# Value products four heads wide, part of ScalarE's work on GpSimd or dropped, and a new step order in a two-layer transformer kernel

## What was changed

The value products pvw and pvf take 4 heads in one step, 4 steps a batch in place of 8, and the buffer prob has 4 slots in place of 3. The square ahead of the norms (norm) and the high parts of kinds 2 and 3 (high 0 and 1) are made on GpSimd, not on ScalarE. The parts of the row maxima of all 4 head groups share one set of 32 rows, so that mT is 128 x 256 and not 128 x 1024; a selecting matrix pickb takes the place of the ones. In layer 1 the product of the query and key weights (wqk1) and that of the value and output weights (wvo1) are made once ahead of the loop; a batch projects one 128-wide tile for the scores and one for the values, and the step w1 and the copies of o1T and of k go. The row sums of layer 1's softmax come out of a column of ones in v1 and not from an accumulator read. hqT is copied in one piece for each half. SCHEDULE is laid anew, with some lags changed. The core of the diff:

```diff
+HIGH_ON_POOL = (0, 1)
...
-    ("table", 0, -1), ("wln", 0, -1), ("c", 1, 0), ("sq", 0, 0), ("fadd", 0, -1), ("pvf", 7, -1), ("oF", 0, -1),
-    ("m", 4, 0), ("wexp", 0, -1), ("ln0", 0, 1), ("experts", 0, 0), ("wln", 1, -1), ("c", 2, 0), ("c", 3, 0),
...
-    ("pvf", 6, 0), ("down", 0, -2), ("mul", 2, 0), ("arctan", 1, 0), ("p1T", 0, -1), ("choose", 4, 1), ("mul", 3, 0),
-    ("arctan", 2, 0), ("gu", 1, -1), ("arctan", 3, 0), ("choose", 5, 1), ("hmul", 1, -1),
+    ("table", 0, -1), ("c", 2, 0), ("s1", 0, -2), ("wln", 0, -1), ("fadd", 0, -1), ("finf", 0, -1), ("wln", 1, -1),
+    ("quanth", 1, -2), ("wexp", 0, -1), ("s1e", 0, -2), ("c", 3, 0), ("wexp", 1, -1), ("wln", 2, -1), ("wexp", 2, -1),
...
+    ("arctan", 3, 0),
 ]
 LAG = {(s, a): lag for s, a, lag in SCHEDULE}
...
-        mstk = sb("mstk", [P, NT, HEADS, FULL_GROUP], BF16)
-        mT = sb("mT", [P, 4, T], BF16)
+        mstk = sb("mstk", [P, NT, 4, FULL_GROUP], BF16)
+        mT = sb("mT", [P, T], BF16)
+        pick = sb("pick", [P, 8])
+        pickb = sb("pickb", [P, 4, P], BF16)
         oCs = sb("oCs", [P, 2, T])
...
-        SETUP_USES = len(TRANSPOSES) + len(BIAS_ROWS)
+        PRODUCTS = [(wload[:, 4, :], wload[:, 5, :], wqk1[:, :]), (wload[:, 6, :], wout1T[:, :], wvo1[:, :])]
...
@@ -506,17 +517,33 @@
                     pool.wait_ge(s_x[p], due(s_x[p], b, LANDED[p]))
                     pool.wait_ge(s_x1, due(s_x1, b - 2))
                     nc.gpsimd.tensor_tensor(acc[:, p, :, :], xt[:, p, :, :], bc(bob[:, :], 1, NT), ALU.add).then_inc(s_acc0, 1)
+                if stage == "norm":
+                    pool.wait_ge(s_nsum, due(s_nsum, b - 1))
+                    pool.wait_ge(s_qkc, due(s_qkc, b))
+                    cos = qk[:, 0:2, :, :, :].rearrange("p k j h d -> p (k j h) d")
+                    nc.gpsimd.tensor_tensor(qsq[:, :, :], cos, cos, ALU.mult).then_inc(s_qsq, 1)
                 if stage == "unit":

                     pool.wait_ge(s_nnr, due(s_nnr, b))
                     pool.wait_ge(s_qkc, due(s_qkc, b))
                     cos = qk[:, 0:2, :, :, :].rearrange("p k j h d -> p (k j h) d")
                     nc.gpsimd.tensor_tensor(cos, cos, bc(rn[:, :], 2, HD), ALU.mult).then_inc(s_stkq, 1)
-                if stage == "stack":
+                if stage == "high" and arg in HIGH_ON_POOL:

                     kind = KINDS[arg]
                     src, hi, lo = stack_parts(kind)
-                    pool.wait_ge(s_stk1, due(s_stk1, b, arg + 1))
+                    pool.wait_ge(s_qkf, due(s_qkf, b))
+                    pool.wait_ge(s_stkTp, due(s_stkTp, b - 1, arg + 1))
+                    one = unity[:, :].unsqueeze(2).unsqueeze(3).broadcast_to([P, NT * HEADS, 2, HD])
+                    nc.gpsimd.tensor_tensor(hi, src, one, ALU.mult).then_inc(s_stk1p, 1)
+                if stage == "stack":
+
+                    kind = KINDS[arg]
+                    src, hi, lo = stack_parts(kind)
+                    if arg in HIGH_ON_POOL:
+                        pool.wait_ge(s_stk1p, due(s_stk1p, b, HIGH_ON_POOL.index(arg) + 1))
+                    else:
+                        pool.wait_ge(s_stk1, due(s_stk1, b, arg + 1 - len(HIGH_ON_POOL)))
                     nc.gpsimd.tensor_tensor(lo, src, hi, ALU.subtract).then_inc(s_stk, 1)
                 if stage == "fadd":
...
-                    activate(qsq[:, :, :], qk[:, 0:2, :, :, :].rearrange("p k j h d -> p (k j h) d"),
-                             ACT.Square).then_inc(s_qsq, 1)
                 if stage == "guess":
                     act.wait_ge(s_nsum, due(s_nsum, b))
                     act.wait_ge(s_stkq, due(s_stkq, b - 1))
...
+                if stage == "high" and arg not in HIGH_ON_POOL:
...
                     act.wait_ge(s_e, due(s_e, b - 1))
-                    activate(mT[:, :, :], bankb[k], ACT.Copy).then_inc(s_mT, 1)
...
-                    activate(prob[:, arg % 3, :], psS[:, slot, :, :, :].rearrange("p a k q -> p (a k q)"), ACT.Exp,
+                    act.wait_ge(s_pvf, due(s_pvf, b, arg // 2 - 1))
+                    activate(prob[:, arg % 4, :], psS[:, slot, :, :, :].rearrange("p a k q -> p (a k q)"), ACT.Exp,
...
                     act.wait_ge(s_s1p, due(s_s1p, b - 1))
-                    activate(qk1T[:, :, :].rearrange("p k t -> p (k t)"), bank[:, :], ACT.Copy).then_inc(s_qk1T, 1)
...
-                                 accum_out=sum1[:, j:j + 1]).then_inc(s_p1, 1)
+                        activate(p1[:, blocks, :], p1[:, blocks, :], ACT.Exp, bias=nm1[:, j:j + 1]).then_inc(s_p1, 1)
                 if stage == "p1T":
                     bank, k = misc_bank(stage, 0, 0)
                     act.wait_ge(s_p1Tp, due(s_p1Tp, b))
...
-                if stage == "o1":
-                    bank, k = misc_bank(stage, 0, 0)
-                    act.wait_ge(s_o1p, due(s_o1p, b))
-                    act.wait_ge(s_w1p, due(s_w1p, b - 1))
-                    activate(o1T[:, :], bank[:, 0:T], ACT.Copy).then_inc(s_o1T, 1)
...
                     bank, k = misc_bank(stage, j, 0)
                     act.wait_ge(s_hTp, due(s_hTp, b, j + 1))
                     act.wait_ge(s_dnp, due(s_dnp, b - 1))
-                    activate(hqT[:, j, 0:NCH - 1, :].rearrange("p c q -> p (c q)"), bank[:, 0:(NCH - 1) * P],
-                             ACT.Copy).then_inc(s_hT, 1)
...
                     link = chained(dve, s_mparts, b)
-                    link(nc.vector.tensor_copy(mstk[:, :, :, 0], nmax[:, :, :]))
-                    link(nc.vector.tensor_tensor(nres[:, :, :], nmax[:, :, :], mstk[:, :, :, 0], ALU.subtract))
-                    link(nc.vector.tensor_copy(mstk[:, :, :, 1], nres[:, :, :]))
-                    link(nc.vector.tensor_tensor(mstk[:, :, :, 2], nres[:, :, :], mstk[:, :, :, 1], ALU.subtract), False)
+                    def part(c):
+                        return mstk[:, :, :, 0:16].rearrange("p j h (g c) -> p j g h c", c=4)[:, :, :, :, c]
+
+                    top_score = nmax[:, :, :].rearrange("p j (g h) -> p j g h", h=4)
+                    rest = nres[:, :, :].rearrange("p j (g h) -> p j g h", h=4)
+                    link(nc.vector.tensor_copy(part(0), top_score))
+                    link(nc.vector.tensor_tensor(rest, top_score, part(0), ALU.subtract))
+                    link(nc.vector.tensor_copy(part(1), rest))
...
                     nc.vector.tensor_reduce(nm1[:, 1:2], p1[:, 1:3, :], AX.XY, ALU.max, negate=True).then_inc(s_nm1, 1)
-                if stage == "rs1":
-                    dve.wait_ge(s_p1, due(s_p1, b))
-                    dve.wait_ge(s_x2, due(s_x2, b - 1))
...
                     fp4(dve, xn1[:, :, :].rearrange("p j d -> p (j d)"), xq1[:, :, :].rearrange("p j d -> p (j d)"),
                         (qxa, qxr, qxe), s_qx, b, arg)
-                if stage == "w1":
-                    bank, k = misc_bank(stage, 0, 0)
-                    dve.wait_ge(s_w1p, due(s_w1p, b))
+                if stage == "o1":
+                    bank, k = misc_bank(stage, 0, 0)
+                    o = bank[:, 0:NT * (D + 1)].rearrange("p (j d) -> p j d", j=NT)
+                    dve.wait_ge(s_o1p, due(s_o1p, b))
+                    dve.wait_ge(s_x2, due(s_x2, b - 1))
+                    nc.vector.reciprocal(rs1[:, :], o[:, :, D]).then_inc(s_rs1, 1)
                     dve.wait_ge(s_rs1, due(s_rs1, b))
                     dve.wait_ge(s_y, due(s_y, b - 1))
                     for j in range(NT):
-                        nc.vector.scalar_tensor_tensor(x2[:, j, :], bank[:, j * D:(j + 1) * D], rs1[:, j:j + 1], x1[:, j, :],
...
-                    for g in range(4):
-                        for j in range(NT):
-                            ins = transpose(bankb[k][:, g, j * P:(j + 1) * P], cols[:, j, g, :], identb[:, :])
+                    cols = mstk[:, :, :, :].rearrange("p j h c -> p j (h c)")
+                    for j in range(NT):
+                        ins = transpose(bankb[k][:, 0, j * P:(j + 1) * P], cols[:, j, :], identb[:, :])
                     ins.then_inc(s_mTp, 1)
                 if stage == "e":

...
-                            ins = mm(psS[:, slot, a, kt, :], onesb[rows(hh), :], mT[rows(hh), g, :], start=False, stop=True)
+                            ins = mm(psS[:, slot, a, kt, :], pickb[rows(hh), g, :], mT[rows(hh), :], start=False, stop=True)
                     ins.then_inc(s_e, 1)
...
                 if stage == "pvf":
-                    pv(arg, prob[:, arg % 3, :], vf, s_prob, arg + 1, s_pvf, b, p)
+                    pv(arg, prob[:, 2 * (arg % 2):2 * (arg % 2) + 2, :].rearrange("p u c -> p (u c)"), vf, s_prob, 2 * arg + 2, s_pvf,
+                       b, p)
                 if stage == "pvw":
                     pe.wait_ge(s_qkc, due(s_qkc, b))
-                    pv(arg, curve[:, p, arg * UC:(arg + 1) * UC], vc, s_pow, arg // 2 + 1, s_pvc, b, p)
+                    pv(arg, curve[:, p, 2 * arg * UC:2 * (arg + 1) * UC], vc, s_pow, arg + 1, s_pvc, b, p)
```

(82 more changed lines are left out.)

105 lines of the change are left out of this document (47 added, 58 removed).

## What the kernel has to compute

```python
# layer 0, xn = layernorm(x); 16 heads of 8 features
Q, K = l2norm(heads(Wq)), l2norm(heads(Wk)); V = heads(Wv)
cos_sim = clip(einsum('bhtd,bhsd->bhts', Q, K), -0.999, 0.999)
W = maximum(1.0 - arccos(cos_sim) / pi, EPS) ** 16
W = W / (sum(W, axis=-1, keepdims=True) + EPS)
attn_a = einsum('bhts,bhsd->bhtd', W, V) @ Wo.T + bo
attn_b = softmax(q @ k.T / sqrt(8)) @ v              # 16 heads, with biases
moe = sum over the top 2 of 8 experts of gate * (xn @ W_experts[e] + b_experts[e])
x = x + attn_a + attn_b + moe
# layer 1, xn = layernorm(x); one head of 128 features, causal
q, k, v = split(xn @ w_qkv.T)
attn_1 = softmax(causal(q @ k.T / sqrt(128))) @ v @ w_out.T
h = silu(fp4(xn) @ fp4(w_gate).T) * (fp4(xn) @ fp4(w_up).T)   # 352 wide
x = x + attn_1 + fp4(h) @ fp4(w_down).T
```

## Baseline

| | us | share of the span |
|---|---|---|
| time, median of 3 | 2045.9 | |
| profiled execution, its own time | 2050.03 | |
| its span | 2048.2 | |
| ScalarE (ACT) busy | 1875.9 | 92% |
| VectorE (DVE) busy | 1790.3 | 87% |
| TensorE (PE) busy | 1625.1 | 79% |
| GpSimd (POOL) busy | 1062.5 | 52% |

### One profiled run, no edit

One profiled execution on the slowest core, in us unless ns is written; L12 is line 12 of the kernel. 1 busy time (PEld: TensorE's weight loads), 2 busy tenths in 40 slices (PEclk: granted clock), 3 DMA queues, 4 the chain that ended last, 5 costly groups with the idle time before them and its releaser, 6 DMA issues.

```text
span 2048.2 us, 39684 instructions
## 1 busy us (share of the span) xinstructions
PE 1625.1 (79%) x12405; PEld 796.0 (39%) x12405; DVE 1790.3 (87%) x4071; ACT 1875.9 (92%) x2144; POOL 1062.5 (52%) x448
## 2 busy tenths in 40 slices
PE   2678788888888888888888888888888888887865
PEld 1233444433444443344444334444433444443433
DVE  5778989999998999999899999989999998998844
ACT  2399999999999999999999999999999999999991
POOL 1455555456555545655554565555456555545520
PEclk9979999999999999999999999999999999999875
DMA  1000000000000000000000000000000000000000
GB/s 41 4 4 1 6 6 0 5 6 5 6 5 6 0 5 6 5 6 5 6 0 5 6 5 6 5 6 0 5 6 5 6 5 6 0 5 7 4 4 6
DMA packets 21059, 11.21 MB, mean 5 GB/s; under 512 B 1431, under 2 KB 20953, under 8 KB 20956
## 3 DMA queue, kind: packets, MB, share of 16 engines
q1 hardware_dynamic: 20956, 10.20, 1.7%
HBM read 6.00 MB, written 4.19 MB: 5 GB/s over the span
## 4 chain that ended last, share of the span: by engine, by line
ACT 40%; DVE 23%; issue 22%; PE 13%; POOL 1%; DVEq 1%; ACTq 1%; SPq 0%; DMA 0%; POOLq 0%
ACT curve L532 21%; ACT root L532 7%; ACT prob L532 3%; PE psM L1167 3%; DVE nmax L858 3%; DVE curve L848 3%; PE psM L1004 2%; ACT L563 2%; ACT L636 1%; PE psV L1199 1%; DVE h L421 1%; ACT hqT L532 1%; POOL qk L514 1%; PE psM L1151 1%; DVE hqT L417 1%
## 5 line engine op out<-in xcount | busy, mean ns | idle before, releaser
L532 ACT ACTIVATE curve<-curve 128x2048 f32<-128x2048 f32 x384 | 717.7, 1902 | 4.8 <-POOL curve L503 3.4
L500 POOL TENSOR_TENSOR root<-curve 128x2048 f32<-128x2048 f32 x128 | 460.1, 3600 | 426.1 <-DVE curve L852 425.9
L532 ACT ACTIVATE root<-root 128x2048 f32<-128x2048 f32 x256 | 484.4, 1905 | 8.1 <-POOL root L500 7.8
L503 POOL TENSOR_TENSOR curve<-curve,root 128x2048 f32<-128x2048 f32 x64 | 348.8, 5452 | 93.3 <-ACT root L532 93.3
L852 DVE TENSOR_SCALAR curve<-psS 128x1024 f32<-128x1024 f32 x256 | 306.0, 1216 | 25.3 <-PE psS L1035 19.1
L858 DVE TENSOR_REDUCE nmax<-psS 128x4 f32<-128x1024 f32 x256 | 308.8, 1214 | 7.2 <-PE psS L1044 6.9
L1199 PE MATMUL psV<-prob,vf 128*32 128x256 f32 x2048 | 270.8, 425 | 3.9 <-ACT prob L532 0.6
L532 ACT ACTIVATE prob<-psS 128x1024 f32<-128x1024 f32 x256 | 261.3, 1021 | 11.8 <-PE psS L1065 11.0
L1199 PE MATMUL psV<-curve,vc 128*32 128x256 f32 x2048 | 225.4, 408 | 40.0 <-ACT curve L532 36.3
L520 POOL TENSOR_TENSOR stk<-qk,stk 128x512 f16<-128x512 f32 x128 | 168.4, 1325 | 155.3 <-ACT stk L532 155.3
L848 DVE TENSOR_TENSOR curve<-curve,root 128x2048 f32<-128x2048 f32 x64 | 177.7, 2777 | 5.6 <-ACT root L532 5.6
(11 more groups left out here) (190 smaller groups left out, 2856.9 us busy)
## 6 DMA issues: line engine op xcount, KB each, us to landing
xt<-in_L_attn_x SPq DMA_DIRECT2D x32, 128.0 KB, 2.2
out<-yo SPq DMA_DIRECT2D x32, 128.0 KB, 1.8
we<-in_L_ffn_W_experts SPq DMA_DIRECT2D x1, 512.0 KB
curve<-in_L_attn_w_qkv SPq DMA_DIRECT2D x1, 192.0 KB
curve<-in_L_ffn_w_down SPq DMA_DIRECT2D x1, 176.0 KB
curve<-in_L_ffn_w_gate SPq DMA_DIRECT2D x2, 64.0 KB
curve<-in_L_ffn_w_up SPq DMA_DIRECT2D x2, 64.0 KB
curve<-in_L_ffn_W_qkv SPq DMA_DIRECT2D x1, 128.0 KB
```

The lines of the kernel that those rows point to most:

```text
L500: nc.gpsimd.tensor_tensor(root[:, two], curve[:, p, two], curve[:, p, two], ALU.mult).then_inc(s_sq, 1)
L503: nc.gpsimd.tensor_tensor(curve[:, p, two], curve[:, p, two], root[:, two], ALU.mult).then_inc(s_half[0], 1)
L532: return nc.scalar.activation(out, in_, func, **kw)
```

## Expected

ScalarE was taken to bound the steady stage at 60.0 us per batch; relieved to VectorE's level plus 2 us of waiting, a batch takes 57.1, 2.9 less, 90 us over some 31 batches: 2046 - 90 = 1956 us, 8 in 10 between 1915 and 2005.

## On the chip

The kernel now needs 2.2% less time.

The changed kernel takes 2003.18 us, the median of 4 runs (2000.86 to 2003.76), the kernel before on the same chip 2047.32 us. The ratio is 0.9777, with a 95% interval of 0.9765 to 0.9789: 44 us faster, where 90 were forecast.

A forecast was written before the change was run, and what follows sets the result against it.

The forecast's parts named there:

- ScalarE's relief: Steady stage: casts, square, accumulator reads and copies leave ScalarE, 3.3 us per batch plus about 0.35, down to 54.7 us.
- VectorE level with it: Steady stage: VectorE loses and gains almost nothing, stays near 54.9 us per batch, level with ScalarE's 54.7.
- The waiting of two level engines: Steady stage: ScalarE and VectorE wait for each other 2 us per batch, where ScalarE had 1.7 alone; batch about 57.1.
- GpSimd colliding with VectorE as the way to the other side: Steady stage: GpSimd's 4 us more costs VectorE as much, plus 1.5 us waiting: 60.4 us per batch, kernel 2060; slower: 0.06.
- Filling and draining to stay: Start and end of the kernel: 2046 - 32 x 60 = 126 us beside the batches, unchanged.

## Afterwards

### Why the prediction was half right

**ScalarE's relief: right.** The prediction took 3.3 us per batch off ScalarE, and 0.35 for smaller copies, down to 54.7 us. Measured over the steady batches (the mean of 20, between the starts of VectorE's 7th and 27th addition for the output) it went from 58.2 to 55.0 us.

**VectorE level with it: right in the mean.** Forecast 54.9 us per batch, measured 55.26, of which 1.1 are a hold that is told below; GpSimd was to reach 37 and has 37.04. TensorE went from 49.4 to 44.95 us, mostly in the value products.

**The waiting of two level engines: the step that failed.** The prediction allowed 2 us of mutual waiting on top of 54.9 and so had a batch of 57.1 us (the two add up to 56.9), 2.9 us less than before. Measured, ScalarE idles 3.9 us in a mean batch of 58.88 us. A smaller part is the start: the 60.0 us that the prediction took for a batch before the change are the length of the stretch that it read, and the mean batch was 59.74. So a batch lost 0.86 us and not 2.9, which is 28 us over 32 batches where the prediction had 90. ScalarE's largest waits in the changed kernel from 400 to 1600 us are these (waited for, us in total, times, longest):

```profile
ACT xqT L559 <- PE psM L1169: 34.3, 19, 5.5
ACT u1T L559 <- PE psM L1132: 11.7, 10, 1.3
ACT prob L559 <- PE psS L1084: 11.1, 25, 0.8
ACT ocT L559 <- PE psM L1109: 8.8, 20, 0.7
```

The largest is for the transposes of xq, and 5.5 us of it come at once, in every fourth batch. There VectorE's second comparison of 16 columns starts 0.11 us after GpSimd's product of curve and root and is held until that ends, 4.5 us in place of 0.16; all behind it on VectorE is late, TensorE's transposes of xq wait 3.8 us for VectorE's copy of stkT, and ScalarE waits for them. With these comparisons moved ahead by a few steps of the list the kernel took 1984.3 us, 19 us less; with them moved one step the other way, so that GpSimd's product has nearly always begun, it took 2087.5 us, 84 more. So the holds and their place in the order are shown to be a cause of the shortfall, 19 of the 47 us between 1956 and 2003.

The rest of the shortfall is not taken apart. With the hold gone ScalarE still idles 3.3 us per batch and VectorE 4.3, in some nine waits of up to 2.8 us, most of them ended by TensorE. TensorE's granted clock, a mean over its two levels of 1.2 and 2.4 GHz, fell from 0.94 to 0.88 of full speed from 400 to 1600 us, when TensorE had less to do, and its 128-column transposes of the stack went from 220 to 231 ns. That the clock can lengthen a batch is shown by batches with the same steps in the same order: with the hold gone one took 63.7 us at 0.74, where the one before it took 56.6 at 0.89, and with the old work in the new order they alternate between 61.8 us at 0.91 and 67.9 at 0.70, and TensorE, at its lower level for the first 20 us of the long ones, is busy 19.5 of those 20. How much of the changed kernel's 3.9 us of waiting is the clock's stays open, as no run held the clock and kept the work.

**GpSimd colliding with VectorE as the way to the other side: the mechanism was right, its size too large and its form wrong.** The prediction named it as a threat of 60.4 us per batch, by 4 us of slowing in proportion to GpSimd's 4 us more. VectorE's excess, summed over all operations against the shortest duration of each in either kernel, grew from 5.4 to 6.1 us per batch only, and what was added is not spread over all operations, but a hold of single ones. Some holds of the kernel before are gone: the product on curve fell from 2777 to 2452 ns, and the fp4 steps on 704 columns that took 1371 and 1296 now take about 890. Others came in their place.

**Filling and draining to stay: wrong by 17 us, in favour.** The prediction took what is left of 2046 us beside 32 batches, 126 us, and kept it. With the measured batches it was 2047.3 - 32 x 59.74 = 136 us before and is 2003.2 - 32 x 58.88 = 119 after. So of the 44 us gained the steady batches brought 27.6 and the ends 16.6. The gain is at the end: the last four intervals between VectorE's additions for the output sum to 165 us and summed to 190 before. From the first of them to the end of the span ScalarE has 131.6 us of work where it had 142.9, and idles 36 us where it idled 51. Neither half of the change alone does it: with the old order and the new work these four intervals sum to 201 us, with the new order and the old work to 182.

**What made the kernel faster.** The main cause is that ScalarE, which was busy 58.2 us of each 59.7, has 3.3 us less to do per batch, but only together with an order laid for the new work. With the square and two casts alone put back on ScalarE (and the comparisons moved ahead), the kernel took 2077.5 us against 1984.3 with them on GpSimd: 93 us for 1.7 us of work per batch, as ScalarE then also waits 2.0 us at a cast, for a scaling on GpSimd that now stands behind subtractions waiting for ScalarE. With all the new work but the old order it took 2208.4 us, with the new order but the old work 2189.5 us, where before is 2048.5 us. These two are single fits of one half to the other, and part of their loss is TensorE's lower clock: in the second 79 of 141 us, in the first an unknown part. The prediction priced the relief as if the order and the clock were neutral.

### What to carry to other kernels

Where several engines walk one list and two of them are over 90% busy, work taken off one need not be worth its length: here the order had to be laid anew for it, and the gain came only from both together. Look at batches one by one, cut at an event of each, and not at means: a pattern over four batches showed a hold of 4.5 us in an operation whose median is 160 ns and whose mean from 400 to 1600 us is 677. Read TensorE's granted clock batch by batch too: in one of the runs it was what parted batches of 61.8 us from batches of 67.9, and a run that is to show what an order costs has to be compared at a like clock. Before moving work to GpSimd, look which small VectorE operations with both operands in SBUF, or copies and scalings within SBUF, stand beside its long instructions, and place them ahead or put operations that read PSUM there.

### What the runs showed of the hardware

A VectorE operation of 16 columns can last as long as a GpSimd instruction of 2048. How close the two starts are matters: of the two comparisons in the long batch the first began 0.03 us after GpSimd's product and was not held, the second began 0.11 us after it and was. The held ones all work within SBUF: besides the comparison a scaling of qxa, in the timeline of VectorE of the changed kernel

```profile
1036.97 0.95 DVE L419 TENSOR_SCALAR qxa<-qxa 128x16 f32<-128x16 f32 x1 [0.24 <-issue]
```

took 0.95 us where its shortest is 0.17, and ends with GpSimd's product

```profile
1036.81 1.08 POOL L530 TENSOR_TENSOR qk<-qk,rn 128x512 f32<-128x512 f32 x1 [2.42 <-DVE rn L807]
```

that began 0.16 us before it. Operations that read PSUM ran beside GpSimd unhindered (95 row maxima that overlapped its long product from 400 to 1600 us were 8 ns over their shortest on average), and so did reductions, reciprocals and index searches within SBUF. The other way round GpSimd waits: its long product took 6.34 us from 1054.92 on, where the one at 1045.47 took 4.58, since VectorE's own product had begun 0.33 us ahead of it and ran beside it for 1.95 us:

```profile
1054.59 2.28 DVE L862 TENSOR_TENSOR curve<-curve,root 128x2048 f32<-128x2048 f32 x1
```

The Trainium skill (SBUF — State Buffer, section "SBUF: two separate sides") says that VectorE and GpSimd have one pair of SBUF ports in common, and that whichever starts first, a GpSimd instruction or a VectorE one in a two-port mode or with two SBUF inputs (this last only against a GpSimd instruction that reads SBUF), keeps it for the whole instruction while the other stands still. This trace agrees, with 4.50 us for 0.16 on the second comparison, whose two inputs are in SBUF. Why the first one, 0.03 us behind GpSimd's start, passed is not shown. The page's section "Who interferes with whom" leaves out reductions and instructions with at most one SBUF input outside those modes; the 8 ns above agree with that too.

TensorE's clock can decide a batch. With the old work in the new order TensorE ran the first 20 us of every other batch at 0.50 of its full clock and those of the batches between at 1.00; a matmul of 512 fp32 columns took 1142 ns and 645 ns there, and the batches 67.9 and 61.8 us.

Unexpected too was that TensorE ran the value products four at a time even when the program gave them in pairs of heads (94.7 and 94.6 us for the same count), and that 16 of them take about as long as 8 did: 1.2 us a step (97.5 us for 81 steps) against 1.05 (170.6 for 162).
